# Relation attention with another order, normalisations on ScalarE, and a quarter of the bias added by VectorE in PSUM

## The chip, the core and the metric

The kernel runs on one core of a Trainium2 chip. The metric is the device time of one execution in microseconds. A core has five engines, each with a queue of its own that runs in order: TensorE (PE; its weight loads are listed as PEld), VectorE (DVE), ScalarE (ACT), GpSimd (POOL) and SyncE (SP), which issues DMAs. An engine waits for another by a semaphore: `wait_ge` holds everything that is queued behind it.

## What is computed

The program is a decoder of two layers on `x` of 16 batches x 112 rows x 256. The change lies in the fourth of its six stages, the attention of the second layer, with 16 heads of 16. Cut to what matters:

```python
q, k, v = x @ Wq.T + bq, x @ Wk.T + bk, x @ Wv.T + bv         # 16 heads of 16
attn_scores = einsum('bihd,bjhd->bhij', q, k) / hd ** 0.5
logits = li[:, :, None, :] + lj[:, None, :, :] + rel_b         # li, lj: x times rel_W, 3 relations
bias = einsum('bijk,hk->bhij', softmax(logits), logical_bias)
gate = sigmoid(x @ gate_W.T + gate_b)                          # one per row and head
attn_weights = softmax(attn_scores + gate * bias)
x = layernorm(x + (attn_weights @ v) @ Wo.T + bo)
```

The stage also makes its own input: `x = layernorm(x2 + gate0 * y)` from the rows of the expert stage ahead of it.

## The kernel before

The program is written in blocks, one per stage, with a barrier of all engines between them. In each block every engine has its list of instructions in a fixed, hand-written order, and semaphores count batches. The block of the change is the function `relation_attention`; `d_` names are its tiles.

A batch is 112 rows on partitions. The loop `for n in range(-3, B + 2)` stands once in each engine's code, and each pass of it, a round, works on several batches at different depths: `n + 3` is loaded, normalised (the third layer norm, `l3`) and transposed to `xt`; for `n + 2` PE makes values, gate and relation columns, keys and queries; for `n + 1` POOL forms the relation bias and PE the scores; for `n` DVE adds scores and bias and finds the maxima; for `n - 1` ACT takes the exponentials, PE transposes them and multiplies by the values; for `n - 2` the output is projected, added and normalised (`ln`), and stored. Rounds 2 to 12 are full, that is, all depths have a batch.

The relation bias of a batch is 16 heads of 112 x 112. After the softmax over three relations only two differences count, so a head's bias is `coef[head, 0] * rp[0] + coef[head, 1] * rp[1]`, with `rp` a tile of 112 x 112 per relation and `coef` one number per row. POOL makes it in four quarters `r` of four heads (`relations`, L1019): two products of 112 x 448 (L1023) and their sum (L1028). The scores of quarter `r` lie in PSUM bank `r`, and DVE adds the two (L1270) into `sc`.

A layer norm takes, on DVE, statistics (`bn_stats`, `bn_aggr`) and variance plus epsilon, on POOL the power -1/2 (`rstd`, L93), and on DVE the normalisation itself, one subtract-and-multiply of 112 x 256: L1337 for `n + 3`, L1347 for `n - 2`. The transposed rows are copied from PSUM by DVE (L1350). Four groups `g` of transposed probabilities are drained from PSUM, 0 and 2 by ACT (L1205), 1 and 3 by DVE (L1258), each engine with its own bank. PE's other lines: values L1075, side columns L1077, relation columns L1085, keys and queries L1099, output projection L1162, reciprocals L1133, rows L1142. ACT copies the reciprocals at L1217, and takes keys and queries at L1224 and L1228.

## Time and profile before

| what | value |
|---|---|
| median of 3 runs | 1925.89 us (1916.01 to 1926.49) |
| the profiled execution, own time | 1928.09 us |
| its span, first to last instruction | 1926.3 us |
| busy in the span | PE 1527.3, DVE 931.7, ACT 685.6, POOL 624.7 us |
| granted TensorE clock, mean | 0.867 |
| relation attention, first DVE addition of rows to end of last normalisation | 524.5 to 842.4 us |

A group of instructions is shown as line, engine, operation, tile out <- tiles in, partitions x elements and type, count, then busy us and mean ns of one, then the engine's idle time just before them and what ended it. A stretch of the windows shows length, then busy us (and instructions) of PE, PEld, DVE, ACT and POOL, then the granted clock as a share of full speed, the DMA engines' share and GB/s. A waits row names who waited, for whom, the total, the number of waits and the longest. The mean of a group holds time in which an instruction was begun and held.

### The profile page before, as it was taken

The page shows a single profiled execution, that of the slowest core. Times are in us where ns is not written, and L with a number is a line of the kernel's source. Part 1 is how long each engine was busy: PE and PEld are TensorE (multiplying, and loading weights), DVE is VectorE, ACT ScalarE, POOL GpSimd, SP SyncE. Part 2 cuts the span into 40 slices and gives each one's busy share as a digit, 9 for nine tenths or more (in the row PEclk, how much of TensorE's full clock was granted, in tenths as well). Part 3 has the DMA queues.
Part 4 walks back from the last instruction along what each step waited for, and adds up shares of the span by engine and source line. Part 5 has one row for each costly group of instructions (what it writes and reads, how often), then busy time and mean ns, then how long its engine had stood idle before and what let it go on. Part 6 is the DMA issues. An engine that isn't in the chain of part 4 may idle for free. (4 is left out here: it accounts for less than half of the span.)

```text
span 1926.3 us, 28479 instructions
## 1 busy us (share of the span) xinstructions
PE 1527.3 (79%) x9790; PEld 1111.7 (58%) x9790; DVE 931.7 (48%) x2480; ACT 685.6 (36%) x2089; POOL 624.7 (32%) x606
## 2 busy tenths in 40 slices
PE   4536870899366766648989998999889999999997
PEld 3326750899355655534555555555566677776664
DVE  5633451122178999825777677777513111111242
ACT  2312320121035555524766666666612111111110
POOL 0002234000367778713444444444331500002500
PEclk7667875899777787757998999999879999999998
DMA  2133418799300000028776667766670104450100
GB/s 64 48 96 104 140 54 288 237 341 342 113 8 14 13 13 9 8 61 238 213 208 178 189 191 203 205 198 184 209 213 12 54 19 140 152 153 21 43 14 20
DMA packets 191884, 241.21 MB, mean 125 GB/s; under 512 B 30445, under 2 KB 179032, under 8 KB 191250
## 3 DMA queue, kind: packets, MB, share of 16 engines
q1 hardware_dynamic: 182802, 229.29, 39.1%
q0 software_dynamic: 8960, 10.35, 1.9%
q8 instruction: 70, 1.15, 0.3%
q14 instruction: 52, 0.43, 0.1%
HBM read 172.75 MB, written 69.82 MB: 126 GB/s over the span
## 5 line engine op out<-in xcount | busy, mean ns | idle before, releaser
L1519 POOL TENSOR_TENSOR f_sc<-f_sc,f_mask 112x1500 f32<-112x1500 f32 x64 | 199.0, 3110 | 301.2 <-DVE f_sc L1794 301.2
L1703 ACT ACTIVATE f_sc<-f_sc,f_nmax 112x375 f32<-112x375 f32 x256 | 153.7, 604 | 6.5 <-DVE f_nmax L1802 6.4
L1610 PEld LDWEIGHTS ps<-f_ident,f_sc 112*125 112x125 f32 x768 | 98.3, 196 | 83.1 <-issue 64.8
L2289 DVE TENSOR_TENSOR g_h<-ps,g_sil 128x448 f32<-128x448 f32 x64 | 40.0, 624 | 205.3 <-ACT g_sil L2162 205.3
L1610 PE MATMUL ps<-f_ident,f_sc 112*125 112x112 f32 x768 | 121.4, 297 | 14.1 <-ACT f_sc L1703 7.5
L1794 DVE TENSOR_TENSOR f_sc<-ps,f_rel_in 112x750 f32<-112x750 f32 x128 | 115.4, 932 | 33.7 <-PE ps L1555 33.5
L2162 ACT ACTIVATE g_sil<-ps 128x448 f32<-128x448 f32 x64 | 34.8, 544 | 248.5 <-PE ps L2057 248.5
L1802 DVE CUSTOM_DVE_ANT_0 f_sc<-f_sc,ps 112x375 f32<-112x375 f32 x256 | 122.8, 536 | 0.0
L1696 ACT ACTIVATE f_pt<-ps 125x448 f32<-125x448 f32 x192 | 96.4, 534 | 70.8 <-PE ps L1610 70.4
L1023 POOL TENSOR_TENSOR d_rel<-d_coef,d_rp 112x448 f32<-112x448 f32 x128 | 119.5, 954 | 5.4 <-DVE d_rp L1344 5.4
L2057 PE MATMUL ps<-xt,sg 128*128 128x448 f32 x256 | 108.5, 547 | 0.9 <-ACT g_yd L2178 0.6
L2057 PE MATMUL ps<-xt,su 128*128 128x448 f32 x256 | 107.2, 541 | 0.0
L1574 PE MATMUL ps<-f_pe,f_qr 32*112 32x375 f32 x512 | 89.6, 541 | 17.0 <-DVE f_sc L1794 13.5
L2071 PE MATMUL ps<-sd,g_h 128*128 128x256 f32 x448 | 101.6, 379 | 0.0
L2071 PEld LDWEIGHTS ps<-sd,g_h 128*128 128x128 f32 x448 | 85.1, 190 | 21.2 <-issue 11.0
L1823 DVE COPY f_rel_out<-ps 112x750 f32<-112x750 f32 x64 | 60.1, 939 | 75.2 <-PE ps L1574 75.2
L1197 ACT ACTIVATE d_sc<-d_sc,d_shift 112x112 f32<-112x112 f32 x256 | 95.2, 378 | 0.0
L1555 PE MATMUL ps<-f_kt,f_qc 32*112 32x375 f32 x512 | 86.3, 530 | 9.8 <-ACT f_kt L1761 4.7
L767 PEld LDWEIGHTS ps<-c_xt,c_w 128*128 128x128 f32 x672 | 80.6, 197 | 2.7 <-issue 1.7
L767 PE MATMUL ps<-c_xt,c_w 128*128 128x128 f32 x672 | 81.0, 280 | 1.1 <-ACT c_xt L797 1.1
L2030 POOL MEMSET g_rg<- 128x3584 f32 x1 | 3.1, 3084 | 230.1 <-PE ps L2143 230.1
L2327 DVE TENSOR_TENSOR g_rh<-ps,g_sil 128x282 f32<-128x282 f32 x64 | 28.9, 452 | 100.1 <-ACT g_sil L2194 100.1
(368 smaller groups left out, 3191.8 us busy)
## 6 DMA issues: line engine op xcount, KB each, us to landing
c_w<-in_L_ffn_W SPq DMA_DIRECT2D x42, 1024.0 KB, 6.1
rel<-f_rel_out SPq DMA_DIRECT2D x64, 658.0 KB, 4.3
f_rel_in<-rel SPq DMA_DIRECT2D x64, 656.2 KB, 6.1
g_rg<-in_L_ffn_rg SPq DMA_DIRECT2D x8, 1024.0 KB, 11.5
g_ru<-in_L_ffn_ru SPq DMA_DIRECT2D x8, 1024.0 KB, 12.6
g_rd<-in_L_ffn_rd SPq DMA_DIRECT2D x8, 1024.0 KB, 10.8
b_ct<-in_ctx_T SPq DMA_DIRECT2D x16, 375.0 KB
b_cr<-in_ctx SPq DMA_DIRECT2D x16, 375.0 KB
```

What stands on the lines that cost most here:

```text
L767: mm = nc.tensor.matmul(ps[:, bank, col:col + MT], w1[:, u, k, f * 128:(f + 1) * 128], xt[:, u, k, :], start=k == 0, stop=k == DK - 1)
L1023: nc.gpsimd.tensor_tensor(out[:, p, r, :, :].rearrange("p (j e) s -> p j e s", j=2), ordered(coef[:, u, :, k])[:, r, :, :].unsqueeze(3).br ...
L1197: op = nc.scalar.activation(sc[:, b % 2, r, g, :], sc[:, b % 2, r, g, :], ACT.Exp, bias=shift[:, b % 2, 4 * r + g:4 * r + g + 1], accum_ou ...
L1519: nc.gpsimd.tensor_tensor(part, part, mask[:, n % 2, :].unsqueeze(1).broadcast_to([S, 4, C]), ALU.mult).then_inc(s["mul"], 1)
L1574: mm = nc.tensor.matmul(ps[0:S, r, 0:C], qr[rows, b % 2, j, e, :], pe_t[rows, j, :], start=True, stop=True)
L1610: mm = nc.tensor.transpose(ps[0:CP, t, r * S:(r + 1) * S], sc[:, 4 * g + r, c * CP:(c + 1) * CP], ident[:, :])
L1696: nc.scalar.activation(out, src.rearrange("p (k s) -> p k s", s=S), ACT.Copy).then_inc(s["drained"], 1)
L1703: op = nc.scalar.activation(sc[:, h, :], sc[:, h, :], ACT.Exp, bias=nmax[:, h:h + 1], scale=-1.0, accum_out=rsum[:, b % 2, head:head + 1])
L1794: nc.vector.tensor_tensor(sc[:, part, :], ps[0:S, 2 * half:2 * half + 2, 0:C], rel_in[:, g, 2 * half:2 * half + 2, :], ALU.add).then_inc(s ...
L1802: op = nc.vector.tensor_tensor_reduce(sc[:, h, :], sc[:, h, :], ps[0:S, MASK_BANK, 0:C], scale=-1.0, scalar=3.0e38, op0=ALU.add, op1=ALU.m ...
L2057: mm = nc.tensor.matmul(ps[:, u % 2 + bank, 0:HALF], wt[:, k, f * 128:(f + 1) * 128], xt[:, k, cols], start=k == 0, stop=k == DK - 1)
L2071: mm = nc.tensor.matmul(ps[:, 4 + i // 2, i % 2 * D:(i % 2 + 1) * D], h[:, f % 2, i * 128:(i + 1) * 128], sd[:, f, :], start=f == 0 and i ...
```

## The change

Four things change in `relation_attention`, and nothing elsewhere.

- POOL forms three quarters of the relation bias in place of four. The fourth (heads 6, 7, 14, 15, PSUM bank 3) is added by DVE with eight `scalar_tensor_tensor` of 112 x 112: four compute `rp[0] * coef + score` in place in PSUM, four `rp[1] * coef + that` into `sc`.
- ACT applies both normalisations as `x * rstd + shift`. For that DVE writes the negated mean and POOL multiplies it by `rstd` (`norm_shift`, a product of one column). ACT also copies the transposed rows.
- ACT drains all four groups of probabilities, from both banks, two of them between the exponentials.
- The order changes: DVE's side and value additions go ahead of the score additions; POOL's broadcast of the reciprocals opens its round; on PE the reciprocals are transposed behind the relation columns, and group 3 ahead of group 2.

```diff
@@ constants and tiles
-        agg = m.sb("d_agg", [S, U, 4])
+        agg = m.sb("d_agg", [S, U, 5])
...
@@ gpsimd
+                def norm_shift(n, agg, ln):
+                    pool.wait_ge(s[ln + "_rstd"], n)
+                    pool.wait_ge(s[ln + "_neg"], n)
+                    nc.gpsimd.tensor_tensor(agg[:, 4:5], agg[:, 4:5], agg[:, 3:4], ALU.mult).then_inc(s[ln + "_shift"], 1)
...
                 for n in range(-3, B + 2):
+                    if live(n - 2):
+                        pool.wait_ge(s["rinv"], n - 1)
+                        nc.gpsimd.tensor_copy(rx[:, :].rearrange("p (h d) -> p h d", h=H), rinv[:, :].unsqueeze(2).broadcast_to([S, H, HD])).then_inc(s["rx"], 1)
...
                     if live(n - 1):
+                        pool.wait_ge(s["x3"], n)
                         nc.gpsimd.tensor_tensor(x[:, (n - 1) % KX, :], x[:, (n - 1) % KX, :], bo[:, :], ALU.add).then_inc(s["h1"], 1)
+                    if live(n + 1):
+                        relations(n + 1, 2)
                     if live(n + 3):
                         rstd(nc, pool, s, n + 4, agg[:, (n + 3) % U, :], mhalf[:, :], ln="l3")
-                    if live(n + 1):
-                        relations(n + 1, 2)
+                        norm_shift(n + 4, agg[:, (n + 3) % U, :], "l3")
                     if live(n - 2):
                         rstd(nc, pool, s, n - 1, agg2[:, (n - 2) % U, :], mhalf[:, :])
-                    if live(n + 1):
-                        relations(n + 1, 3)
+                        norm_shift(n - 1, agg2[:, (n - 2) % U, :], "ln")
...
@@ tensor
                         turn_probs(n - 1, 0)
-                    if live(n - 2):
-                        turn_reciprocals(n - 2)
-                    if live(n - 1):
                         turn_probs(n - 1, 1)
                     if live(n + 2):
                         relation_columns(n + 2)
+                    if live(n - 2):
+                        turn_reciprocals(n - 2)
+                    if live(n + 2):
                         key_query(n + 2)
                     if live(n - 2):
                         project_out(n - 2)
                     if live(n - 1):
+                        turn_probs(n - 1, 3)
                         turn_probs(n - 1, 2)
-                        turn_probs(n - 1, 3)
...
@@ scalar
                 def turned(b, g):
-                    act.wait_ge(s["t_act"], 2 * b + g // 2 + 1)
+                    act.wait_ge(s[("t_act", "t_dve")[g % 2]], 2 * b + g // 2 + 1)
...
-                        for g in range(Q):
-                            exp(n - 1, g)
+                        exp(n - 1, 0)
+                        exp(n - 1, 1)
                         turned(n - 1, 0)
+                        exp(n - 1, 2)
+                        turned(n - 1, 1)
+                        exp(n - 1, 3)
...
                     if live(n - 1):
+                        turned(n - 1, 3)
                         turned(n - 1, 2)
...
+                    if live(n + 3):
+                        q = (n + 3) % U
+                        act.wait_ge(s["l3_shift"], n + 4)
+                        nc.scalar.activation(x[:, (n + 3) % KX, :], x[:, (n + 3) % KX, :], ACT.Identity, bias=agg[:, q, 4:5], scale=agg[:, q, 3:4]).then_inc(s["x3"], 1)
+                    if live(n - 2):
+                        q = (n - 2) % U
+                        act.wait_ge(s["ln_shift"], n - 1)
+                        nc.scalar.activation(x[:, (n - 2) % KX, :], x[:, (n - 2) % KX, :], ACT.Identity, bias=agg2[:, q, 4:5], scale=agg2[:, q, 3:4]).then_inc(s["x4"], 1)
+                    if live(n + 3):
+                        act.wait_ge(s["xt"], n + 4)
+                        nc.scalar.activation(xt[:, (n + 3) % U, :, :], ps[:, ROW_BANK, 0:DK * S].rearrange("p (k s) -> p k s", k=DK), ACT.Copy).then_inc(s["xt_sb"], 1)
@@ vector
-                    if live(c):
-                        dve.wait_ge(s["score"], c + 1)
-                        for r in range(Q):
-                            dve.wait_ge(s["rel"], c * Q + r + 1)
-                            nc.vector.tensor_tensor(sc[:, c % 2, r, :, :], ps[0:S, r, 0:4 * S].rearrange("p (g s) -> p g s", g=Q), rel0[:, c % 2, r, :, :], ALU.add).then_inc(s["sc"], 1)
...
+                    if live(c):
+                        dve.wait_ge(s["score"], c + 1)
+                        for g in range(Q):
+                            head = g // 2 * HG + 6 + g % 2
+                            op = nc.vector.scalar_tensor_tensor(ps[0:S, 3, g * S:(g + 1) * S], rp[:, c % U, 0, :], coef[:, c % U, head, 0:1],
+                                                                ps[0:S, 3, g * S:(g + 1) * S], ALU.mult, ALU.add)
+                        op.then_inc(s["direct"], 1)
+                        for r in range(Q - 1):
+                            dve.wait_ge(s["rel"], c * (Q - 1) + r + 1)
+                            nc.vector.tensor_tensor(sc[:, c % 2, r, :, :], ps[0:S, r, 0:4 * S].rearrange("p (g s) -> p g s", g=Q), rel0[:, c % 2, r, :, :], ALU.add).then_inc(s["sc"], 1)
+                        dve.wait_ge(s["direct"], c + 1)
+                        for g in range(Q):
+                            head = g // 2 * HG + 6 + g % 2
+                            op = nc.vector.scalar_tensor_tensor(sc[:, c % 2, 3, g, :], rp[:, c % U, 1, :], coef[:, c % U, head, 1:2],
+                                                                ps[0:S, 3, g * S:(g + 1) * S], ALU.mult, ALU.add)
+                        op.then_inc(s["sc"], 1)
...
-                    if live(n - 1):
-                        drain_turned(n - 1, 1)
...
+                        nc.vector.tensor_scalar(agg[:, y % U, 4:5], agg[:, y % U, 0:1], -1.0, None, ALU.mult).then_inc(s["l3_neg"], 1)
...
-                    if live(n - 1):
-                        drain_turned(n - 1, 3)
-                    if live(y):
-                        dve.wait_ge(s["l3_rstd"], y + 1)
-                        nc.vector.tensor_scalar(x[:, y % KX, :], x[:, y % KX, :], agg[:, y % U, 0:1], agg[:, y % U, 3:4], ALU.subtract, ALU.mult).then_inc(s["x3"], 1)
...
-                        nc.vector.tensor_scalar(x[:, o % KX, :], x[:, o % KX, :], agg2[:, o % U, 0:1], agg2[:, o % U, 3:4], ALU.subtract, ALU.mult).then_inc(s["x4"], 1)
-                    if live(y):
-                        dve.wait_ge(s["xt"], y + 1)
-                        nc.vector.tensor_copy(xt[:, y % U, :, :], ps[:, ROW_BANK, 0:DK * S].rearrange("p (k s) -> p k s", k=DK)).then_inc(s["xt_sb"], 1)
```

On DVE the passage from one full round to the next, before (`rp` relation probabilities, `vm` values, `side` gate and relation columns, `sc` scores, `top` maxima):

```order
L1344 TENSOR_TENSOR d_rp<-d_re,d_rr 112x224
L1347 TENSOR_SCALAR d_x<-d_x,d_agg 112x256
L1350 COPY d_xt<-ps 128x224
L1265 RECIPROCAL d_rinv<-d_rsum 112x16
L1270 TENSOR_TENSOR d_sc<-ps,d_rel 112x448 x4
L1273 TENSOR_TENSOR d_side<-ps,d_bside 112x19
L1278 TENSOR_TENSOR d_vm<-ps,d_bv 112x8x16 x2
```

and now:

```order
L1369 TENSOR_TENSOR d_rp<-d_re,d_rr 112x224
L1280 RECIPROCAL d_rinv<-d_rsum 112x16
L1283 TENSOR_TENSOR d_side<-ps,d_bside 112x19
L1288 TENSOR_TENSOR d_vm<-ps,d_bv 112x8x16 x2
L1294 SCALAR_TENSOR_TENSOR ps<-d_rp,d_coef,ps 112x112 x4
L1299 TENSOR_TENSOR d_sc<-ps,d_rel 112x448 x3
L1303 SCALAR_TENSOR_TENSOR d_sc<-d_rp,d_coef,ps 112x112 x4
L1308 TENSOR_REDUCE d_top<-d_sc 112x16
```

The second normalisation and the row copy are gone, side and values stand ahead of the scores, and four plus four fused instructions stand around three score additions.

ACT's round before, from its sixteen exponentials on (`pt` transposed probabilities, `rt` reciprocals, `kt` and `qm` keys and queries, `re` relation exponentials):

```order
L1197 ACTIVATE d_sc,d_rsum<-d_sc,d_shift 112x112 x16
L1205 ACTIVATE d_pt<-ps 112x448
L1217 ACTIVATE d_rt<-ps 128x224
L1221 ACTIVATE d_ge<-d_side 112x16
L1224 ACTIVATE d_kt<-ps,d_bk 128x112 x2
L1228 ACTIVATE d_qm<-ps,d_bqm,d_pms 128x112 x4
L1205 ACTIVATE d_pt<-ps 112x448
L1235 ACTIVATE d_re<-d_rd 112x336
```

and now, from its third group of exponentials on (eight exponentials and a drain stand ahead of these rows):

```order
L1203 ACTIVATE d_sc,d_rsum<-d_sc,d_shift 112x112 x4
L1211 ACTIVATE d_pt<-ps 112x448
L1203 ACTIVATE d_sc,d_rsum<-d_sc,d_shift 112x112 x4
L1226 ACTIVATE d_rt<-ps 128x224
L1230 ACTIVATE d_ge<-d_side 112x16
L1233 ACTIVATE d_kt<-ps,d_bk 128x112 x2
L1237 ACTIVATE d_qm<-ps,d_bqm,d_pms 128x112 x4
L1211 ACTIVATE d_pt<-ps 112x448 x2
L1245 ACTIVATE d_re<-d_rd 112x336
L1249 ACTIVATE d_x<-d_x,d_agg 112x256
L1253 ACTIVATE d_x<-d_x,d_agg 112x256
L1256 ACTIVATE d_xt<-ps 128x224
```

The exponentials are parted by two drains, and behind the relation exponentials stand the two normalisations and the row copy, ahead of the next round's exponentials.

POOL from one broadcast of the reciprocals to the last instruction ahead of the next, before (`rx` broadcast reciprocals, `rel` bias, `agg` statistics of the two layer norms):

```order
L1039 COPY d_rx<-d_rinv 112x256
L1023 TENSOR_TENSOR d_rel<-d_coef,d_rp 112x448 x2
L1028 TENSOR_TENSOR d_rel<-d_rel 112x448
L1043 TENSOR_TENSOR d_x<-d_x,d_bo 112x256
L93 TENSOR_TENSOR d_agg<-d_agg,d_mhalf 112x1
L1023 TENSOR_TENSOR d_rel<-d_coef,d_rp 112x448 x2
L1028 TENSOR_TENSOR d_rel<-d_rel 112x448
L93 TENSOR_TENSOR d_agg<-d_agg,d_mhalf 112x1
L1023 TENSOR_TENSOR d_rel<-d_coef,d_rp 112x448 x2
L1028 TENSOR_TENSOR d_rel<-d_rel 112x448
L1023 TENSOR_TENSOR d_rel<-d_coef,d_rp 112x448 x2
L1028 TENSOR_TENSOR d_rel<-d_rel 112x448
```

and now (the last four rows are power and product of either layer norm):

```order
L1038 COPY d_rx<-d_rinv 112x256
L1028 TENSOR_TENSOR d_rel<-d_coef,d_rp 112x448 x2
L1033 TENSOR_TENSOR d_rel<-d_rel 112x448
L1028 TENSOR_TENSOR d_rel<-d_coef,d_rp 112x448 x2
L1033 TENSOR_TENSOR d_rel<-d_rel 112x448
L1049 TENSOR_TENSOR d_x<-d_x,d_bo 112x256
L1028 TENSOR_TENSOR d_rel<-d_coef,d_rp 112x448 x2
L1033 TENSOR_TENSOR d_rel<-d_rel 112x448
L93 TENSOR_TENSOR d_agg<-d_agg,d_mhalf 112x1
L1022 TENSOR_TENSOR d_agg<-d_agg 112x1
L93 TENSOR_TENSOR d_agg<-d_agg,d_mhalf 112x1
L1022 TENSOR_TENSOR d_agg<-d_agg 112x1
```

The broadcast opens the round, and three quarters of three instructions stand ahead of both powers; before, two did ahead of the first power, with a quarter between the powers.

## Rows read from the trace of the kernel before

**Rows 1.** Busy time by stretch: eleven full rounds, a quick and a slow round

```profile
584.26:784.62 200.36, 137.62 (x1364) 117.92 (x1364) 181.79 (x375) 108.34 (x478) 156.41 (x180) 0.81 0.04 11
622.99:639.46 16.47, 9.73 (x124) 8.19 (x124) 15.99 (x35) 10.96 (x50) 13.90 (x17) 0.94 0.06 15
658.00:676.95 18.95, 14.12 (x124) 12.14 (x124) 16.80 (x35) 9.29 (x42) 13.98 (x17) 0.73 0.05 13
```

**Rows 2.** Groups of instructions, DVE, 584.2 to 784.7

```profile
L1270 DVE TENSOR_TENSOR d_sc<-ps,d_rel 112x448 f32<-112x448 f32 x44 | 23.7, 593 | 1.0 <-POOL d_rel L1028 1.0
...
L1258 DVE COPY d_pt<-ps 112x448 f32<-112x448 f32 x22 | 13.4, 611 | 0.0
...
L1337 DVE TENSOR_SCALAR d_x<-d_x,d_agg 112x256 f32<-112x256 f32 x11 | 10.8, 978 | 0.0
...
L1347 DVE TENSOR_SCALAR d_x<-d_x,d_agg 112x256 f32<-112x256 f32 x11 | 8.7, 787 | 0.0
...
L1309 DVE SCALAR_TENSOR_TENSOR d_x<-d_yg,gate,d_xr 112x256 f32<-112x256 f32 x11 | 5.3, 478 | 0.0
L1278 DVE TENSOR_TENSOR d_vm<-ps,d_bv 112x128 f32<-112x128 f32 x22 | 5.2, 277 | 0.0
...
L1319 DVE TENSOR_TENSOR d_x<-ps,d_x 112x256 f32<-112x256 f32 x11 | 4.7, 425 | 4.6 <-PE ps L1162 4.6
L1350 DVE COPY d_xt<-ps 128x224 f32<-128x224 f32 x12 | 4.5, 378 | 0.0
```

**Rows 3.** Who waited for whom, 584.2 to 784.7 (us, times, longest)

```profile
DVE d_rl L1298 <- PE ps L1085: 5.4, 9, 1.6
DVE d_x L1319 <- PE ps L1162: 4.6, 6, 1.0
...
DVE d_side L1273 <- PE ps L1077: 2.0, 4, 0.5
```

**Rows 4.** Timeline of DVE, one round (start us, us, line)

```profile
694.93 2.14 DVE L1270 TENSOR_TENSOR d_sc<-ps,d_rel 112x448 f32<-112x448 f32 x4
...
697.08 0.47 DVE L1278 TENSOR_TENSOR d_vm<-ps,d_bv 112x128 f32<-112x128 f32 x2
```

**Rows 5.** Single lines, whole stage (xcount: ns min/median/max)

```profile
L1347 DVE TENSOR_SCALAR d_x<-d_x,d_agg x16: 399/404/1252, 604.5 to 841.9; 112x256 f32<-112x256 f32 x16
...
L1344 DVE TENSOR_TENSOR d_rp<-d_re,d_rr x16: 391/956/1097, 540.3 to 800.5; 112x224 f32<-112x224 f32 x16
```

**Rows 6.** Groups of instructions, ACT, 400 to 950

```profile
L1197 ACT ACTIVATE d_sc<-d_sc,d_shift 112x112 f32<-112x112 f32 x256 | 95.2, 378 | 0.0
...
L1228 ACT ACTIVATE d_qm<-ps,d_bqm,d_pms 128x112 f32<-128x112 f32 x64 | 23.3, 456 | 0.0
...
L1205 ACT ACTIVATE d_pt<-ps 112x448 f32<-112x448 f32 x32 | 17.4, 542 | 44.6 <-PE ps L1122 44.6
...
L1224 ACT ACTIVATE d_kt<-ps,d_bk 128x112 f32<-128x112 f32 x32 | 9.6, 351 | 75.7 <-PE ps L1099 75.7
...
L797 ACT ACTIVATE c_xt<-ps 128x256 f32<-128x256 f32 x12 | 4.6, 384 | 10.3 <-PE ps L757 10.3
```

**Rows 7.** Groups of instructions, POOL, 584.2 to 784.7

```profile
L1023 POOL TENSOR_TENSOR d_rel<-d_coef,d_rp 112x448 f32<-112x448 f32 x91 | 84.9, 953 | 2.0 <-DVE d_rp L1344 2.0
L1028 POOL TENSOR_TENSOR d_rel<-d_rel 112x448 f32<-112x448 f32 x45 | 50.9, 1131 | 6.5
L93 POOL TENSOR_TENSOR d_agg<-d_agg,d_mhalf 112x1 f32<-112x1 f32 x22 | 12.3, 561 | 35.5 <-DVE d_agg L1315 35.5
```

**Rows 8.** Timeline of PE, a slow round, then a quick one

```profile
658.13 2.05 PE L1075 MATMUL ps<-d_wv,d_xt 128*112 128x256 f32 x4 [2.62 <-DVE d_xt L1350]
...
665.69 1.91 PE L1099 MATMUL ps<-d_xt,d_wk 128*128 128x112 f32 x8
667.39 1.46 PE L1099 MATMUL ps<-d_xt,d_wq 128*128 128x112 f32 x8
...
699.72 1.06 PE L1099 MATMUL ps<-d_xt,d_wk 128*128 128x112 f32 x8
```

More of the change, by code:

```diff
@@ L965, in relation_attention @@
         s = m.sems("d", "weights ones ident0 ident hm pm mhalf vzero pre x3p x3 xt xt_sb kq kt qm vside lj side v ge ge1 gt coef rl rm rd re rs"
-                   " rr rp rel0 rel1 rel score sc top ntop shift prob t_act t_dve pt_act pt_dve pv rinv rx r rt att o h1 h2 x4"
-                   " l3_stats l3_aggr l3_vare l3_rstd ln_stats ln_aggr ln_vare ln_rstd")
+                   " rr rp rel0 rel1 rel direct score sc top ntop shift prob t_act t_dve pt_act pt_dve pv rinv rx r rt att o h1 h2 x4"
+                   " l3_stats l3_aggr l3_vare l3_rstd l3_neg l3_shift ln_stats ln_aggr ln_vare ln_rstd ln_neg ln_shift")
         gathered = [m.sem(f"d_gathered{u}") for u in range(B)]
@@ L1201, in turned @@
                 def turned(b, g):
-                    act.wait_ge(s["t_act"], 2 * b + g // 2 + 1)
+                    act.wait_ge(s[("t_act", "t_dve")[g % 2]], 2 * b + g // 2 + 1)
                     if g == 0 and b:
                         act.wait_ge(s["pv"], b)
-                    nc.scalar.activation(pt[:, g, :, :], ps[0:S, A_BANK, 0:4 * S].rearrange("p (h s) -> p h s", h=4), ACT.Copy).then_inc(s["pt_act"], 1)
+                    nc.scalar.activation(pt[:, g, :, :], ps[0:S, (A_BANK, V_BANK)[g % 2], 0:4 * S].rearrange("p (h s) -> p h s", h=4), ACT.Copy).then_inc(s[("pt_act", "pt_dve")[g % 2]], 1)
                 for n in range(-3, B + 2):
@@ L1252, in _ @@
                 dve.wait_ge(s["vzero"], 1)
-                def drain_turned(b, g):
-                    dve.wait_ge(s["t_dve"], 2 * b + g // 2 + 1)
-                    if g == 1 and b:
-                        dve.wait_ge(s["pv"], b)
-                    nc.vector.tensor_copy(pt[:, g, :, :], ps[0:S, V_BANK, 0:4 * S].rearrange("p (h s) -> p h s", h=4)).then_inc(s["pt_dve"], 1)
                 for n in range(-3, B + 2):
@@ L1312, in _ @@
                         dve.wait_ge(s["l3_stats"], y + 1)
+                        if y >= U:
+                            dve.wait_ge(s["x3"], y - U + 1)
                         nc.vector.bn_aggr(agg[:, y % U, 0:2], stats[:, y % U, :]).then_inc(s["l3_aggr"], 1)
@@ L1322, in _ @@
                         dve.wait_ge(s["ln_stats"], o + 1)
+                        if o >= U:
+                            dve.wait_ge(s["x4"], o - U + 1)
                         nc.vector.bn_aggr(agg2[:, o % U, 0:2], stats2[:, o % U, :]).then_inc(s["ln_aggr"], 1)
@@ L1325, in _ @@
                         nc.vector.tensor_scalar(agg2[:, o % U, 2:3], agg2[:, o % U, 1:2], LN_EPS, None, ALU.add).then_inc(s["ln_vare"], 1)
+                        nc.vector.tensor_scalar(agg2[:, o % U, 4:5], agg2[:, o % U, 0:1], -1.0, None, ALU.mult).then_inc(s["ln_neg"], 1)
                     if live(w):
```

11 lines of the change are left out of this document (3 added, 8 removed).

## Prediction

> **What bounds the kernel now.** The change lies in one stage, the relation attention, between 524.5 and 842.4 us of the span; before and after it all engines meet at a barrier, so what the stage gains or loses the span gains or loses. I read the windows first, then the groups of each engine, the waits, and the timeline.
>
> The windows give eleven full rounds in 200.36 us, 18.21 each [rows 1]. VectorE (DVE) is busy for 181.79 of it, 16.53 per round or 91%; GpSimd (POOL) for 14.2 per round, ScalarE (ACT) for 9.85. DVE is the bound, and the waits confirm it: it waits 5.4 + 4.6 + 2.0 = 12.0 us for TensorE (PE) in eleven rounds, 1.09 each [rows 3]. The quick round (16.47, granted clock 0.94) has the same DVE work as the slow one (18.95, clock 0.73) [rows 1]: PE at 1.2 GHz puts its waits into DVE's queue. So a round gets shorter where DVE issues less, until another chain is as long.
>
> **The change, part by part, per full round.**
>
> *What DVE loses.* Back to back, two DVE instructions overlap: four score additions of 593 ns take 2.14 us, two value additions of 277 ns take 0.47 [rows 2, 4]. Each so holds the queue about 0.08 less than its duration. Removed: two drains of transposed probabilities, 2 x (0.61 - 0.08) = 1.06; the two normalisations, 0.978 + 0.787 less 0.16 = 1.61; the copy of the transposed rows, 0.378 - 0.08 = 0.30; one of four score additions, 2.14 / 4 = 0.53 [rows 2, 4]. Together 3.50.
>
> *What DVE gets.* Eight scalar_tensor_tensor of 112 x 112, four written back into PSUM, four into SBUF. No row shows one on PSUM. Below, a plain addition of 128 elements from PSUM holds the queue 0.20 (0.47 - 0.277) [rows 2, 4]; above, the scalar_tensor_tensor of 256 elements, 0.478 - 0.08 = 0.40 [rows 2]. With the fused form 0.05 dearer than the plain one at 256 elements (478 against 425) [rows 2], I take 0.25, nearest the row of like size: 2.0, with ends 1.6 and 3.2. Two negated means of one column are at most 0.15 each and wait for nothing new, 0.2. DVE nets 2.2 - 3.5 = -1.3, with ends -1.7 and 0.
>
> The Trainium skill, "VectorE: DVE Perf Modes", section "The DRAIN you can't avoid", says that the next instruction does not start before the pipe is empty. By it the eight would cost their whole 0.33 each, 2.6 in all, the round would be 0.6 longer than I forecast and the time 1919; the overlap of 0.08 in rows 4 speaks against it.
>
> *What the order changes for DVE.* The side and value additions now stand ahead of the score additions, so PE's relation columns, which wait for them, start some 2 us earlier in the round: the wait before L1298 (5.4 of 12.0 us) has cover. The wait before L1319 has none: the output projection stands on PE behind the key and query products, these wait for ACT's copy of the reciprocals, and that copy now stands behind a second drain. I count half of 1.09, 0.55, as gone; the ends are 0 and 1.09. DVE alone then gives 18.21 - 1.3 - 0.55 = 16.36.
>
> *What POOL loses and gets.* A quarter of the relation bias, 2 x 0.953 + 1.131 = 3.04 us, goes; two products of one column come, at most the 0.561 of the power beside them [rows 7]. POOL falls to 14.2 - 3.0 + 1.1 = 12.3. I credit nothing: DVE waited for it 1.0 us in eleven rounds [rows 2], while the power waited 35.5 us for DVE [rows 7].
>
> *What ACT gets.* Two drains of 0.54, the copy of the rows of about 0.36 (0.384 for 256 elements, less 32 x 0.82 ns, the slope between that row and the 0.542 of 448), and two normalisations. No row shows one: 0.384 for 256 elements, plus 0.09 for a bias (0.351 against 0.26 by that slope) and 0.10 for a scale (456 against 351) make 0.58; the end below is 0.38, a plain copy; above, 0.58 + 0.2 [rows 6]. ACT rises from 9.85 to 12.45.
>
> *The chains that come up to DVE.* ACT's queue now closes a ring with PE: sixteen exponentials (6.0) and two drains, the reciprocals, then key and query products on PE (8 + 8 matmuls, 1.91 + 1.46 in a slow round, 2 x 1.06 in a quick one [rows 8]), keys and queries, two drains, two normalisations, the row copy, and the exponentials again. ACT's 12.45, plus 2.1 or 3.4 of PE, plus some 0.2 for the last transposes: 14.8 or 16.1.
>
> A second ring runs over POOL, which starts when DVE's reciprocals open the round: broadcast and bias addition 0.9 (what is left of 14.2 beside four quarters and two powers), three quarters at 3.04, power and product 0.56 each, 11.2; the second power and product, 12.3; ACT's normalisation 0.58 and row copy 0.36, 13.2; then the value and side products on PE, 1.5 to 2.9 (2.05 for the first four in a slow round [rows 8]), 14.7 to 16.1, and DVE opens the next round. ACT waits there with the row copy and the next exponentials queued behind the second normalisation.
>
> Three chains near 16 meet, so the round is not shorter than the longest: I take **16.4**. Eleven rounds give 11 x (18.21 - 16.4) = -19.9.
>
> *Filling and draining.* In the first three rounds a normalisation goes over POOL and ACT: 0.56 + 0.58 against DVE's 0.40 [rows 5, 6, 7], +2.2 us in all; DVE's early waits for POOL's last quarter go. I count zero. At the end the exponentials carry two more drains (0.54) in each of three rounds, and the last normalisation is 0.74 longer: +4. The store of each result is issued by SP behind ACT in place of DVE; only the last counts, and is in this +4. DMAs stay as many.
>
> **The sum.** -19.9 + 4 = -15.9. The profiled execution took 1928.09 us (span 1926.3, 1.8 around it); 1928.1 - 15.9 = **1912**. That execution is 0.1% above the median of the runs shown, 1925.89; I leave that in the range.
>
> **Rivals.**
>
> *More: DVE stays the only bound.* All its waits go and the fused forms cost their lower end: 18.21 - 1.7 - 1.09 = 15.4, 11 x -2.8 + 4 = -27, 1901. For it: the quick round. Against: the two rings, both 16.1 at a slow clock.
>
> *The wait moves.* The normalisations took 0.40 at best, 1.25 at worst [rows 5]; what lies above 0.40 is time in which POOL ran. If those waits pass to the next instruction of the kind (L1344, 391 at best, 956 in the median [rows 5]), the two give back only 0.65, not 1.61. DVE nets -0.35, the round is 18.21 - 0.35 - 0.55 = 17.3, and -10 + 4 gives 1922. Against it: POOL works 2 us less in a round that is 2 us shorter, so a passed-on wait is no longer than the one it replaces, and L1344 already waits today. By the Trainium skill's "SBUF — State Buffer", section "SBUF: two separate sides", a DVE instruction in a two-port mode or with two SBUF inputs and a GpSimd instruction exclude one another for their whole length, which is this rival's mechanism; the spread in rows 5 agrees with it.
>
> *Slower: ACT's queue order.* The second normalisation stands ahead of the row copy, and waits for the whole tail of the older batch. From row copy to row copy, PE slow throughout: exponentials and drains 7.1, reciprocals 0.36, key and query 3.4, output projection 2.05, DVE's addition (0.43) and statistics an estimated 1.5, POOL 1.1, normalisation and copy 0.94: 16.5. With hand-overs of 0.05 at ten steps, 17.0. It decides only if DVE also comes to that addition 1.7 late, held by POOL at two operations ahead of it (0.95 each): 18.7, +5.4 + 4, 1938. From a round of 17.9 on the kernel is no faster; from 18.5 on it is measurably slower. Against it: no round now has PE slow throughout.
>
> **How the numbers follow.** A measurement of this kernel can tell 0.5%, 9.6 us, from no change: below 1916.3 is faster, above 1935.5 slower. The forecast, a round between 15.9 and 16.8, has 0.50 and its own range is 1907 to 1916; more, 0.14; the moved wait, with dearer fused forms on PSUM beside it, 0.25; slower, 0.11. So faster 0.64, same 0.25, slower 0.11. The range leaves out the slower rival and the far end of the first: 1897 (the rings quick too, a round of 15) to 1930.
>
> **What would show it.** Right: rounds of 16 to 17 us; DVE's busy time some 15 per round; fused instructions of 0.30 to 0.35 us each, the next one 0.25 behind; ACT's idle time before L1233 (keys) shrunk, and waits for POOL before L1249 or L1253. Wrong (lines here and before are the new kernel's): fused instructions of 0.45 and more (the PSUM end); L1369 longer than 1.1 us (the moved wait); ACT waiting over 2 us at L1253 (the slower rival); or rounds under 15.5 (the first rival). A granted clock below 0.7 in the full rounds would void the ring lengths.

## The result, and the profile after

| | before | after |
|---|---|---|
| median of 4 runs each, us | 1926.19 (1916.01 to 1931.18) | 1900.23 (1894.73 to 1900.72) |
| span of the profiled execution | 1926.3 | 1893.0 |
| relation attention, first addition of rows to issue of the last store | 317.9 | 297.1 |
| its filling / full round (mean of eleven) / tail | 59.8 / 18.21 / 57.8 | 59.7 / 16.17 / 59.5 |
| relative attention, the stage behind it | 547.5 | 537.1 |

The ratio is 0.9866, 95% interval 0.9831 to 0.99: faster by 1.3%, clear of the noise, and 11.8 us below the forecast. The two spans differ by 33.3 us. The changed stage has 20.8 of it: -22.5 in the full rounds, -0.1 in the filling, +1.8 in the tail. 10.4 lie in the next stage, whose code is the same; 2.4 ahead of the changed stage. Executions of one kernel fall into two groups some 10 us apart (forty of the kernel before: 1915.6 to 1919.1 and 1924.4 to 1934.7), and the traced one of before is in the upper group, so the 10.4 of the next stage need not belong to the change.

The windows of the kernel after, for the eleven full rounds (compare [rows 1]); the numbers behind the length are busy us of PE, PEld, DVE, ACT and POOL, then granted clock, DMA share and GB/s:

```profile
581.77:759.66 177.89, 128.83 (x1398) 107.09 (x1392) 156.94 (x419) 131.93 (x533) 124.86 (x165) 0.90 0.05 13
```

DVE fell from 16.53 to 14.27 busy us per round and is still the busiest, at 88%; ACT rose to 11.99, POOL fell to 11.35. The groups of DVE in that stretch (compare [rows 2]):

```profile
L1299 DVE TENSOR_TENSOR d_sc<-ps,d_rel 112x448 f32<-112x448 f32 x33 | 18.5, 617 | 0.0
L1294 DVE SCALAR_TENSOR_TENSOR ps<-d_rp,d_coef,ps 112x112 f32<-112x112 f32 x44 | 11.6, 333 | 0.0
L1303 DVE SCALAR_TENSOR_TENSOR d_sc<-d_rp,d_coef,ps 112x112 f32<-112x112 f32 x44 | 11.5, 326 | 0.0
...
L1314 DVE TENSOR_TENSOR d_shift<-d_ntop,d_coef 112x16 f32<-112x16 f32 x11 | 8.8, 799 | 0.4
...
L1369 DVE TENSOR_TENSOR d_rp<-d_re,d_rr 112x224 f32<-112x224 f32 x12 | 4.7, 392 | 0.4
...
L1362 DVE TENSOR_TENSOR d_coef<-d_lbias,d_gt 112x48 f32<-112x48 f32 x11 | 2.3, 207 | 0.4
...
L1283 DVE TENSOR_TENSOR d_side<-ps,d_bside 112x19 f32<-112x19 f32 x11 | 2.0, 178 | 14.7 <-PE ps L1083 14.7
```

A fused instruction lasts 0.33 us. L1369 (`rp`), L1344 before, now lasts 392 ns in the mean, where it had a median of 956 [rows 5]. The one wait left in size is that of the side addition, 14.7 us in eleven rounds. The waits of other engines in the same stretch, who for whom, total, times, longest:

```profile
ACT d_kt L1233 <- PE ps L1105: 26.4, 11, 3.6
...
POOL d_agg L93 <- DVE d_agg L1341: 21.6, 11, 3.4
POOL d_rx L1038 <- DVE d_rinv L1280: 20.1, 11, 2.5
...
ACT d_x L1253 <- POOL d_agg L1022: 5.9, 9, 0.7
ACT d_x L1249 <- POOL d_agg L1022: 5.9, 9, 1.0
```

POOL waits in each round for DVE, for the reciprocals and for both statistics: it is not the bound. ACT's new operations cost what was estimated, POOL's product less (groups of ACT and POOL, compare [rows 6, 7]):

```profile
L1253 ACT ACTIVATE d_x<-d_x,d_agg 112x256 f32<-112x256 f32 x11 | 6.6, 599 | 5.9 <-POOL d_agg L1022 5.9
...
L1022 POOL TENSOR_TENSOR d_agg<-d_agg 112x1 f32<-112x1 f32 x22 | 4.2, 192 | 1.7
```

The timeline of one round (start us, length, engine, line; idle time before it and its releaser in brackets):

```profile
649.19 0.18 DVE L1283 TENSOR_TENSOR d_side<-ps,d_bside 112x19 f32<-112x19 f32 x1 [0.69 <-PE ps L1083]
...
649.68 1.05 DVE L1294 SCALAR_TENSOR_TENSOR ps<-d_rp,d_coef,ps 112x112 f32<-112x112 f32 x4
...
661.59 0.15 DVE L1354 TENSOR_SCALAR d_agg<-d_agg 112x1 f32<-112x1 f32 x1
...
661.82 0.55 POOL L93 TENSOR_TENSOR d_agg<-d_agg,d_mhalf 112x1 f32<-112x1 f32 x1 [0.44 <-DVE d_agg L1354]
...
662.45 0.19 POOL L1022 TENSOR_TENSOR d_agg<-d_agg 112x1 f32<-112x1 f32 x1
662.67 0.60 ACT L1253 ACTIVATE d_x<-d_x,d_agg 112x256 f32<-112x256 f32 x1 [0.66 <-POOL d_agg L1022]
...
663.18 0.34 ACT L1256 ACTIVATE d_xt<-ps 128x224 f32<-128x224 f32 x1
...
663.57 1.12 PE L1081 MATMUL ps<-d_wv,d_xt 128*112 128x256 f32 x4 [0.18 <-ACT d_xt L1256]
...
664.09 0.24 DVE L1280 RECIPROCAL d_rinv<-d_rsum 112x16 f32<-112x16 f32 x1
...
664.52 0.48 PE L1083 MATMUL ps<-d_wside,d_xt 128*112 128x19 f32 x4
...
665.03 0.18 DVE L1283 TENSOR_TENSOR d_side<-ps,d_bside 112x19 f32<-112x19 f32 x1 [0.70 <-PE ps L1083]
```

Read it as a ring. From the side addition DVE runs to the start of L1354, the last statistics, without a wait, 12.40 us. Then 3.44 us pass over POOL's power and product, ACT's normalisation and, queued behind it, the row copy, and PE's value and side products, until DVE can add the next side. DVE has work for most of these 3.44, and idles 0.70 at the end. A round is 15.84 here, 16.17 in the mean.

Ten of the eleven rounds no longer follow TensorE's granted clock, whose mean over a round mixes its two levels, 1.2 and 2.4 GHz. Before, a round took 16.47 at 0.94 and 18.95 at 0.73 [rows 1]. After, the first full round took 18.26 at 0.75, and the other ten 15.84 to 16.12, two of them here:

```profile
600.04:616.10 16.06, 12.58 (x128) 10.53 (x124) 14.34 (x39) 11.76 (x49) 11.34 (x15) 0.79 0.06 16
711.92:727.76 15.84, 10.41 (x125) 8.49 (x124) 14.62 (x40) 11.88 (x50) 11.34 (x15) 1.00 0.03 9
```

So the change is worth some 0.6 per round against a quick round of before and 2.9 against a slow one. The mean clock of the full rounds is 0.90 against 0.81; what raised it is not shown.

**A budget for DVE.** Some of DVE's instructions last longer in one round than in another: those that read two tensors from SBUF, the normalisations, and the gate's `ge`. Their shortest durations recur in all traces that have them: `rp` 0.391, `coef` 0.207, `rd` 0.508, `ge` 0.165, `ntop` and `shift` 0.18, normalisation 0.402, gated addition 0.477. What they last beyond that I call *held*. Round less held less waits is DVE's *own list*, issue gaps included. It is an account, not a view; its entries are the groups of DVE. All us per full round, with the mean granted clock of the rounds:

| kernel | clock | round | own list | held | waits | stage | median of runs |
|---|---|---|---|---|---|---|---|
| before | 0.81 | 18.21 | 13.95 | 3.06 | 1.20 | 317.9 | 1926.19 |
| before again | 0.80 | 18.25 | 13.95 | 3.08 | 1.22 | 318.3 | 1929.77 (one run) |
| after | 0.90 | 16.17 | 13.53 | 1.25 | 1.39 | 297.1 | 1900.23 |
| E1 row copy first | 0.92 | 16.03 | 13.53 | 1.68 | 0.82 | 294.1 | 1901.23 |
| E2 quarter back on POOL | 0.88 | 15.44 | 12.27 | 1.80 | 1.36 | 290.5 | 1890.08 |
| E3 normalisations back | 0.88 | 16.72 | 14.06 | 1.18 | 1.48 | 300.6 | 1905.09 |
| E4 drains back | 0.86 | 17.06 | 14.58 | 0.66 | 1.82 | 308.6 | 1910.17 |
| E5 before, POOL's quarter left out | 0.88 | 15.95 | 13.85 | 1.46 | 0.65 | 288.3 | 1893.05 |
| E6 = E2 and E1 | 0.92 | 15.61 | 12.27 | 1.99 | 1.35 | 290.7 | 1888.89 |
| E7 after, no fused quarter | 0.93 | 15.48 | 12.18 | 2.02 | 1.28 | 286.6 | 1890.99 |
| E9 = E2, one drain back | 0.87 | 16.77 | 12.66 | 2.44 | 1.66 | 300.8 | 1899.09 |
| E10 before, order alone | 0.77 | 18.75 | 14.03 | 2.15 | 2.57 | 325.1 | 1923.83 |
| E11 = E2, ACT longer | 0.93 | 15.57 | 12.28 | 1.90 | 1.39 | 291.7 | 1895.01 |
| E12 = E2, DVE longer | 0.87 | 16.19 | 12.59 | 2.09 | 1.51 | 298.7 | 1900.99 |

The change gave 0.42 in the list, 1.81 in held time, and took 0.19 more waiting.

The traces show what the held time is. In the full rounds, all such instructions that last over 0.06 us longer than their shortest, 60 before and 26 after, began while a POOL instruction ran, and so do those of every run below. In the median they take their shortest duration counted from 0.14 us ahead of that instruction's end. One from the round above, 0.18 at its shortest:

```profile
655.07 0.73 POOL L1049 TENSOR_TENSOR d_x<-d_x,d_bo 112x256 f32<-112x256 f32 x1
...
655.38 0.45 DVE L1311 TENSOR_TENSOR d_ntop<-d_top,d_coef 112x16 f32<-112x16 f32 x1
```

### The profile page after: what moved, and what is told of

The parts are those of the page before. It is cut to its first block and busy times, and to the rows that moved or that the text cites. A ratio compares the mean times of both kernels' runs of the same rounds, so it can differ in the third digit from the quotient of the medians.

```text
span 1893.0 us, 28616 instructions
## 1 busy us (share of the span) xinstructions
PE 1503.7 (79%) x9790; PEld 1089.7 (58%) x9790; DVE 900.6 (48%) x2544; ACT 719.4 (38%) x2169; POOL 582.8 (31%) x590
## 5 line engine op out<-in xcount | busy, mean ns | idle before, releaser
L1593 PE MATMUL ps<-f_pe,f_qr 32*112 32x375 f32 x512 | 90.3, 549 | 17.2 <-DVE f_sc L1813 13.7
L1028 POOL TENSOR_TENSOR d_rel<-d_coef,d_rp 112x448 f32<-112x448 f32 x96 | 88.4, 942 | 6.9 <-DVE d_rp L1369 6.8
L2076 PEld LDWEIGHTS ps<-xt,su 128*128 128x128 f32 x256 | 49.3, 193 | 48.4 <-issue 48.4
## 6 DMA issues: line engine op xcount, KB each, us to landing
g_ru<-in_L_ffn_ru SPq DMA_DIRECT2D x8, 1024.0 KB, 12.5
```

The costliest lines, as they stand in the source:

```text
L1593: mm = nc.tensor.matmul(ps[0:S, r, 0:C], qr[rows, b % 2, j, e, :], pe_t[rows, j, :], start=True, stop=True)
L2076: mm = nc.tensor.matmul(ps[:, u % 2 + bank, 0:HALF], wt[:, k, f * 128:(f + 1) * 128], xt[:, k, cols], start=k == 0, stop=k == DK - 1)
```

## The experiments

**Row copy first (E1), quarter back (E2).** Is the second normalisation, ahead of the row copy in ACT's queue, what sets the round? And is the gain POOL's shorter work, or DVE's shorter list? E1 exchanges two blocks of ACT:

```diff
+                        nc.scalar.activation(xt[...
                         act.wait_ge(s["ln_shift"], n - 1)
                         nc.scalar.activation(x[:, (n - 2) % KX, :], ...
-                        nc.scalar.activation(xt[...
```

> On ScalarE the copy of the transposed rows goes ahead of the second normalisation, nothing else differs from the changed kernel. Ring theory (the round is set by DVE's statistics, POOL, second normalisation, row copy, value and side products, DVE): the copy starts 0.7 us earlier, DVE's wait for the side products falls from 1.34 to about 0.7 us per round, rounds of 15.5 in place of 16.17, time about 1893. Queue theory (the sums of DVE's or ScalarE's own work set the round): rounds stay between 16.0 and 16.3, time 1898 to 1902.

E2 drops the eight fused instructions and lets POOL make the fourth quarter, at the end of its round:

```diff
                         norm_shift(n - 1, agg2[:, (n - 2) % U, :], "ln")
+                    if live(n + 1):
+                        relations(n + 1, 3)
-                        for r in range(Q - 1):
+                        for r in range(Q):
```

> All four quarters of the bias are formed by POOL again and added by DVE, the rest is as in the changed kernel. Direct theory (DVE pays only what it issues): eight fused instructions at 0.24 less one addition at 0.53 leave DVE 1.4 us per round shorter, rounds of 14.8 to 15.2, time about 1888. Held theory (what POOL no longer does lets DVE's two-input instructions run unheld): POOL is busy into the end of the round, the probabilities, coefficients and gate take 0.6 to 1.0 us again in place of 0.39, 0.21 and 0.17, rounds of 16 to 16.8, time 1898 to 1908.

E1: ratio 0.9893 (0.9828 to 0.9958). The wait for the side fell from 14.7 to 9.0 us in eleven rounds, and 0.43 per round came back as held time: `rd` lasts 1057 ns in the mean, against 813 after. Round and time, 16.03 and 1901.23, are those of the queue theory. E2: 0.9836 (0.9779 to 0.9893). Its round is 0.73 shorter than after's. But it is not free of POOL: one group of DVE, the gated addition, which lasted 478 ns before [rows 2], shows where:

```profile
L1324 DVE SCALAR_TENSOR_TENSOR d_x<-d_yg,gate,d_xr 112x256 f32<-112x256 f32 x11 | 12.0, 1089 | 0.0
```

Held time is 0.55 per round above after's, at the gated addition and `rp` and not at the coefficients and the gate, which the held theory named; DVE's own list is 1.26 shorter. POOL is busy for 94% of E2's rounds, as its windows show (159.76 of 169.80), and DVE's own waits are for PE and ACT alone:

```profile
581.80:751.60 169.80, 127.86 (x1388) 108.59 (x1380) 148.67 (x343) 129.99 (x530) 159.76 (x198) 0.88 0.05 13
```

**Less POOL work in the old order (E5).** DVE's list is that of before; only POOL's fourth quarter is missing, and DVE adds the third twice.

```diff
-                    if live(n + 1):
-                        relations(n + 1, 3)
...
-                            dve.wait_ge(s["rel"], c * Q + r + 1)
+                            dve.wait_ge(s["rel"], c * (Q - 1) + min(r, Q - 2) + 1)
```

> The kernel before, in which POOL leaves out the fourth quarter of the bias and DVE adds the third quarter to the fourth scores instead, so part of the bias is wrong; DVE's list of instructions is the same. As I predicted (POOL's work is credited with nothing): rounds of 18.0 to 18.3, time 1922 to 1928. Held theory: the time in which DVE's instructions are held, 3.1 us per round, falls by about 1, rounds of 17.0 to 17.4, time 1912 to 1917.

The round went from 18.21 to 15.95, the time to 1893.05, ratio 0.9827 (0.9771 to 0.9883). Of these 2.26, 1.60 are held time, 0.55 waits. Groups of DVE in its full rounds (lines are two lower than before's):

```profile
L1268 DVE TENSOR_TENSOR d_sc<-ps,d_rel 112x448 f32<-112x448 f32 x44 | 23.7, 600 | 0.0
...
L1256 DVE COPY d_pt<-ps 112x448 f32<-112x448 f32 x22 | 13.5, 612 | 0.0
...
L1335 DVE TENSOR_SCALAR d_x<-d_x,d_agg 112x256 f32<-112x256 f32 x11 | 7.9, 718 | 0.0
...
L1345 DVE TENSOR_SCALAR d_x<-d_x,d_agg 112x256 f32<-112x256 f32 x11 | 4.5, 407 | 0.0
L1342 DVE TENSOR_TENSOR d_rp<-d_re,d_rr 112x224 f32<-112x224 f32 x11 | 4.3, 391 | 0.4
```

The normalisations fell from 978 and 787 to 718 and 407 [rows 2], `rp` from a median of 956 [rows 5] to a mean of 391. The drains from PSUM (611 to 612) and the score additions, with one input in PSUM (593 to 600), did not [rows 2]. So three microseconds of POOL taken away shortened DVE's instructions on SBUF, though DVE does the same work and hardly waited for POOL.

The 2.26 are not the price of the quarter alone, as E5's rounds also had the higher clock more often. At a like clock (compare the quick and the slow round of [rows 1]):

```profile
614.62:629.55 14.93, 9.73 (x124) 8.19 (x124) 14.45 (x36) 10.62 (x50) 11.08 (x14) 1.00 0.05 16
596.87:614.62 17.75, 13.92 (x124) 11.95 (x124) 15.79 (x35) 8.88 (x40) 11.00 (x14) 0.72 0.05 14
```

The quick round is 1.54 shorter than before's 16.47, the slow one 1.20 shorter than 18.95. In the quick rounds DVE waits for nothing in either kernel, and its own list is 13.75 in both; held time falls from 2.72 to 1.18, which is the whole difference.

**The fused quarter by itself (E7), and E2 with E1 (E6).** E7 is after without the eight fused instructions; DVE adds POOL's third quarter twice. E6 joins the edits of E1 and E2.

```diff
-                            op = nc.vector.scalar_tensor_tensor(ps[0:S, 3, g * S:(g + 1) * S], rp[...
...
-                        for r in range(Q - 1):
-                            dve.wait_ge(s["rel"], c * (Q - 1) + r + 1)
+                        for r in range(Q):
+                            dve.wait_ge(s["rel"], c * (Q - 1) + min(r, Q - 2) + 1)
```

> The changed kernel without the fused quarter and without POOL's fourth: DVE adds the third quarter to the fourth scores, so part of the bias is wrong; DVE has four additions, POOL three quarters. If the eight fused instructions cost what DVE issues (1.92 less one addition of 0.53) and DVE's own list leads the round: 16.17 - 1.4 = 14.6 to 14.9, time about 1884. If the ring over POOL, ScalarE and PE holds the round instead: 15.2 to 15.6, as with the quarter put back, time about 1890, and POOL's fourth quarter then costs nothing.

> Both edits together: all four quarters on POOL, and ScalarE's row copy ahead of the second normalisation. POOL theory (with four quarters POOL, busy 14.5 of 15.4 us per round and hardly waiting, sets the round): no change against the quarter put back alone, rounds of 15.2 to 15.6, time 1887 to 1893. Ring theory (DVE's wait of 1.0 us per round for the side products is the tail of the ring over the row copy): that wait falls by 0.6, rounds of 14.7 to 15.0, time 1882 to 1886.

E7: 0.9853 (0.9807 to 0.9898), a round of 15.48. E6: 0.985 (0.9801 to 0.99), a round of 15.61. E7 differs from E2 by POOL's fourth quarter alone: 15.48 without, 15.44 with it, so in the new order that quarter costs no time there, though it makes POOL the bound (below). E6 came out within 0.01 us of what its POOL theory said. E7 differs from after by the fused instructions: its list is 1.35 shorter, its round 0.69, because 0.77 came back as held time, at the gated addition above all (group of DVE, E7):

```profile
L1322 DVE SCALAR_TENSOR_TENSOR d_x<-d_yg,gate,d_xr 112x256 f32<-112x256 f32 x11 | 13.6, 1234 | 0.0
```

POOL does here exactly what it does in after, where this instruction lasts 0.475. So what is held hangs on which instructions meet, and not only on how much POOL does.

**Undoing one part (E3, E4), the order alone (E10).** E3 puts both normalisations back on DVE; E4 puts the drains of groups 1 and 3 back; E10 is the kernel before with only the new order of DVE, POOL and PE (group 3 stays behind group 2).

```diff
E3, vector
+                        nc.vector.tensor_scalar(x[:, y % KX, :], x[:, y % KX, :], agg[:, y % U, 0:1], agg[:, y % U, 3:4], ALU.subtract, ALU.mult)...
E4, scalar and vector
-                        turned(n - 1, 1)
...
+                        drain_turned(n - 1, 1)
E10, vector
-                        for r in range(Q):
...
                         nc.vector.tensor_tensor(side...
+                        for r in range(Q):
```

> Both normalisations are done by DVE again, with the row copy, all drains, the fused quarter and the order as in the changed kernel; the negated means and POOL's products go. Direct theory (the two cost DVE what they cost before, 1.61 us): rounds of about 17.6, time about 1916. Held theory (POOL is quiet when DVE reaches them): 0.40 each, less the two negations, 0.6 per round on DVE, but the ring loses ScalarE's 0.6 and POOL's product: rounds of 16.0 to 16.9, time 1898 to 1908.

> Groups 1 and 3 of the transposed probabilities are drained by DVE again, at the places they had, the rest is as in the changed kernel. Direct theory: DVE gets 1.06 us more per round, rounds of 17.1 to 17.3, time about 1911. Ring theory: only the first of the two drains stands ahead of the statistics that the ring starts from, and DVE's wait of 1.3 us for the side products takes the other in: rounds of 16.5 to 16.8, time about 1906.

> The kernel before with the new order alone: side and value additions ahead of the scores on DVE, the broadcast first and the third quarter ahead of the first power on POOL, reciprocals behind the relation columns on PE; every engine does the work it did. Direct theory (DVE's list is as long as before, and only its waits of 1.1 us for PE can go): rounds of 17.1 to 18.2, time 1914 to 1926. Held theory: POOL is as busy as before, the held time stays near 3 us, and its place alone moves: the same rounds, or longer by what POOL now waits for DVE's reciprocals with its first quarter queued behind, up to 18.7.

E3: 0.9899 (0.9845 to 0.9954), the round 0.55 longer than after's, all of it list (+0.53). E4: 0.9953 (0.9928 to 0.9977, ten runs), the round 0.89 longer: list +1.05, waits +0.43, held -0.59. E10: 1.0021 (0.9992 to 1.005, ten runs), no difference in the time, but the round is 0.54 longer than before's: 0.91 of held time goes, 1.37 of waiting comes. Its waits of DVE:

```profile
DVE d_side L1268 <- PE ps L1077: 28.3, 11, 2.6
```

With the side addition at the head of DVE's round its wait has no cover; the mean clock, 0.77, was also the lowest of all runs. The stage of E10 is 7.2 us longer than before's, and the next stage, untouched, 10.8 shorter in that execution; the time alone would have hidden the loss.

**What bounds the round at 15.4 (E9, E11, E12).** ACT waits 33 us for keys in E2's eleven rounds, and PE 23 for ACT's reciprocals ahead of them, which looks like a ring of ACT and PE. The rival that was put on record is the ring over DVE's list. E9 is E2 with the drain of group 1 on DVE, off ACT. E11 and E12 lengthen one queue of E2 each:

```diff
E9, scalar and vector
-                        turned(n - 1, 1)
...
+                        drain_turned(n - 1, 1)
E11, scalar
+                        nc.scalar.activation(spare[:, 0, :, :], ps[:, A_BANK, ...
+                        nc.scalar.activation(spare[:, 1, :, :], ps[:, A_BANK, ...
                         nc.scalar.activation(rt[:, :, :], ps[:, A_BANK, ...
E12, vector
+                        nc.vector.tensor_reduce(spare[:, :], rl[:, p, :, :]...
                         nc.vector.tensor_reduce(rm[:, p, :], rl[:, p, :, :]...
```

> The quarter is put back on POOL as in e2, and group 1 of the probabilities is drained by DVE, at its old place; ScalarE keeps the others. ScalarE-TensorE ring theory (rounds of 15.4 to 15.6 in three kernels, with ScalarE 11.9 busy and 2.6 waiting for keys and queries): the ring loses one drain, rounds of 14.8 to 15.1, time about 1885. Ring over DVE's list (the drain stands ahead of the statistics): the ring over POOL grows by 0.5 and becomes the longest, rounds of 15.6 to 16.0, time 1891 to 1896.

> What bounds the round of 15.43 us of the version with the quarter back on POOL? Here ScalarE copies the transposed reciprocals three times, twice into a spare tile, just ahead of the copy that the key products wait for. Key and query rows overlap by 0.09, so two copies of 0.34 add some 0.5 to ScalarE's queue. Theory ring of ScalarE and TensorE (ScalarE waits for the key products, they for the copy of the reciprocals): the round grows by all of it, to 15.9, the time by some 5 us, to 1895. Theory ring over VectorE's list: ScalarE has slack, the round stays at 15.4 to 15.5 and the time at 1890.

> The counterpart: VectorE makes the maximum over the three relations twice, once into a spare tile, 0.54 long, so some 0.46 more in its list between the side addition and the last statistics. Theory ring over VectorE's list: the round grows by all of it, to 15.9, the time by 5 us, to 1895. Theory ring of ScalarE and TensorE: VectorE's wait for the side products, 1.0 per round, shrinks by as much, the round stays at 15.4 to 15.6, the time at 1890.

E9: 0.9892 (0.9846 to 0.9939), the round 1.33 longer than E2's for one drain of 0.61: list +0.39, held +0.64, waits +0.30. E11: 0.9853 (0.9814 to 0.9893), the round 0.13 longer for two copies of 0.34 more on ACT. E12: 0.9881 (0.984 to 0.9921), the round 0.75 longer for one reduction more on DVE: list +0.32, held +0.29, waits +0.15. The added groups, E11 first, then E12 with its gated addition:

```profile
L1230 ACT ACTIVATE d_spare<-ps 128x224 f32<-128x224 f32 x11 | 3.8, 346 | 0.0
L1229 ACT ACTIVATE d_spare<-ps 128x224 f32<-128x224 f32 x11 | 3.8, 343 | 0.0
```

```profile
L1326 DVE SCALAR_TENSOR_TENSOR d_x<-d_yg,gate,d_xr 112x256 f32<-112x256 f32 x11 | 12.8, 1165 | 0.0
...
L1317 DVE TENSOR_REDUCE d_spare<-d_rl 112x112 f32<-112x336 f32 x11 | 5.9, 538 | 0.4
```

The results follow neither ring: E9's and E12's rounds grew by more than what was added, and E11's by less. What decides is POOL's own queue, which no expectation of these three names. Its waits in E2's eleven rounds:

```profile
POOL d_agg L93 <- DVE d_agg L1332: 1.7, 1, 1.7
POOL d_agg L93 <- DVE d_agg L1345: 0.4, 1, 0.4
```

Both waits are in the first round. From then on POOL waits for nobody, and goes from one broadcast to the next in 15.3 to 15.6 us: its own queue of four quarters sets the round. E11 is the same case, with 2.1 us of waits again and all of them in its first round. In E12 POOL waits for DVE's statistics, which one more reduction makes late:

```profile
POOL d_agg L93 <- DVE d_agg L1334: 7.3, 5, 2.4
POOL d_agg L93 <- DVE d_agg L1347: 3.5, 8, 0.4
```

That is 8.7 us more than in E2, and its eleven rounds are 8.3 longer. In E9 POOL waits 17.2 us, 15.1 more, and the rounds are 14.7 longer. So with four quarters POOL is the bound, and what is added to DVE ahead of the statistics costs what POOL then waits. Whether the ring of ACT and PE has slack beside it stays open. In E11 ACT is busy 0.59 longer per round (136.46 against 129.99 us in eleven) and waits 0.45 less for keys (27.8 against 32.8), but its rounds had a granted clock of 0.93 against 0.88, and in those at 1.00 the wait for keys is 2.0.

**The kernel before once more**, for the spread between two executions of one program:

> The kernel before, unchanged, for a second profile: the relation attention takes 316 to 320 us as in the first; the relative attention behind it, whose code is the same in all kernels, took 547 us there and 537 with the changed kernel. If that belongs to the kernels, it takes 546 to 548 again; if it varies from run to run with the granted clock, it may take anything from 537 to 550.

Rounds of 18.25, 3.08 of it held, and 1.22 of waits: the budget repeats within 0.05. The stage behind took 547.5 us again.

**The better version.** E2 and E6 have medians of 1890.08 and 1888.89, after 1900.23; their intervals overlap after's, so the times against before do not part them. The full rounds do: 15.44 and 15.61 against 16.17. The order with the drains and normalisations moved to ACT is worth keeping; the fused quarter on DVE is not.

## Why it came out so, step by step

- *DVE's own list: right.* The forecast of -1.3 held 0.97 of time in which the normalisations were held (978 and 787 against 0.40 each [rows 2, 5]); without it -0.33, measured -0.42. The eight fused instructions start 0.24 apart ((1.05 - 0.33) / 3), 1.9 per round against 2.0 expected. By the sentence of the Trainium skill's "VectorE: DVE Perf Modes", section "The DRAIN you can't avoid", that the prediction drew on, they would be 0.33 apart; the trace does not show that, and the same section adds that "A next op that is not held starts earlier". E4's list is 1.05 longer, the drains' 1.06 of the forecast.
- *Half of DVE's waits go: wrong.* They rose, 1.20 to 1.39 (for PE 1.09 to 1.34). Those before L1298 and L1319 did go. The side addition, put at the head of the list, took over: it ends the ring from DVE's last statistics over POOL, ACT and PE. In E10, the order alone, waits rose by 1.37, all of them now at that place.
- *"I credit nothing" for POOL's quarter: wrong, and the step that cost most.* The forecast looked at whom DVE waited for, and a held instruction does not show as a wait. E5 prices the quarter at 1.2 to 1.5 per round in the old order at a like clock, and at 2.26 in the mean of its rounds. In after, held time fell by 1.81, where the forecast had only the 0.97 of the two normalisations; the other 0.84 are `rp`, `coef` and `ge` (1.53), which now stand beside POOL's one-column instructions or in its idle time, less what `ntop`, `shift` and `rd` took on (0.66). The order alone took 0.91 of held time off (E10), so how much of the 1.81 is the quarter's stays open.
- *The moved wait: refuted.* L1369 lasts 392 ns, not over 1.1. The rival's mechanism is real, as all held instructions began while POOL ran, but less was passed on (0.66, to `ntop`, `shift` and `rd`) than went. In E5 only instructions of the kinds that the budget counts became shorter. That agrees with the Trainium skill's "SBUF — State Buffer", section "SBUF: two separate sides", where a DVE instruction in a two-port mode, or with two SBUF inputs against a GpSimd one that reads SBUF, and the GpSimd instruction exclude one another. Whether the normalisations and `ge` run in such a mode, no trace here shows.
- *Three chains near 16 meet: wrong in part.* The round, 16.17 against 16.36 for DVE alone and 16.4 in the sum, came near by luck, by two errors that offset: less held time (-0.84), more waiting (1.39, where 1.20 less 0.55 would leave 0.65). One ring sets the round: DVE's list up to the last statistics, then the tail of the second ring as the prediction had it, over POOL's power and product, ACT's normalisation and row copy, and PE's values and side. POOL's three quarters are not in it, as POOL waits for DVE; nor is ACT's ring with PE, as ACT waits for POOL, 1.07 per round. E3 and E4 agree: what they put back on DVE lengthens the round, by 0.55 and 0.89. With four quarters POOL's own queue is the longest, 15.3 to 15.6 (E2).
- *ACT's load: near.* 12.45 forecast, 11.99 measured; the normalisation 0.58 and 0.60; waits for POOL before L1249 and L1253 as said, 0.54 per round each. The wait before L1233 shrank from 51.1 to 26.4 us; how much of that is the higher clock is not shown. POOL's product, bounded by 0.56, takes 0.19.
- *Filling 0 and tail +4: measured -0.1 and +1.8.*
- *The sum: too small.* The profiled execution took 1894.73, 17.3 below 1912. The stage has 4.9 of that (-20.8 against -15.9): 2.6 in the rounds, 2.2 in the tail. The other 12.5 lie outside the stage, where the forecast left all as it was, 10.4 of them in the next stage. The medians are 26.0 apart, 5.2 more than the stage. The round lies within the 15.9 to 16.8 of the forecast, the median below its 1907 to 1916. That it meets the 1901 of the first rival is luck: the round of 15.4 and the DVE without waits that this rival wants did not come.

## What to carry to other kernels

Where GpSimd and VectorE work side by side, compare the mean of each VectorE instruction on SBUF with its shortest: the difference is time on the path that no view of waits shows, and it moves with every change of order. An experiment that takes work from the other engine alone (E5) prices it, if rounds at a like clock are compared. To find the bound, look for the engine that waits for nobody round after round, as POOL in E2; long waits of two engines for each other did not show it. And judge a change by the stage it changes: POOL's quarter cost 1.2 to 1.5 per round in the old order and nothing in the new one, so the price of an edit has to be measured beside the edits it comes with.
